# Spreading softmax reciprocals by transfers through DRAM in place of TensorE passes

### Which function is being tuned?

```
q = xn @ wq.T + bq;  k = (xn @ wk.T + bk) * scaling;  v = xn @ wv.T + bv
lepe = depthwise_conv5x5(v, lepe_w) + lepe_b
qr, kr = theta_shift(q, sin, cos), theta_shift(k, sin, cos)   # per head
qk = einsum('bnlm', qr, kr) + mask                             # 12 x 1024 x 1024 for each image
attn = softmax(qk, axis=-1)
out = einsum('bnlm,bnmd->bnld', attn, v) + lepe
return x + out @ wo.T + bo
```

### What was edited?

For the first three groups of a step VectorE writes the 128x4 reciprocals into the first columns of a 128x32 tile and transposes it in 32x32 blocks; SyncE stores the four useful rows of each block into a 4x128 scratch in DRAM (four transfers) and reads them back, each row spread over 64 partitions (two transfers), into `inv_sb`. VectorE multiplies `pv` with `inv_sb`. The fourth group keeps the old way. `inverse_rows` and `inverse_spread` are SyncE's, `inverse_out` is ScalarE's, the matmuls are TensorE's, `inverse` and `attended` are VectorE's.

```diff
+TURN = 32
-        rowrec = sb("rowrec", [P, NQ], fp32)
+        rowrec = sb("rowrec", [P, NG], fp32)
+        rec_in = sb("rec_in", [P, TURN], fp32)
+        rec_turned = sb("rec_turned", [P, TURN], fp32)
+        inv_sb = sb("inv_sb", [P, GQ], fp32)
...
+            def inverse_rows(t, g):
+                sp.wait_ge(s_turned, t * (NG - 1) + (g + 1))
+                sp.sem_inc(s_gate, 1)
+                sp.wait_ge(s_att, t * NG + g + FREE)
+                for a in range(P // TURN):
+                    sp.dma_start(r_scr[:, a * TURN:(a + 1) * TURN],
+                                 rec_turned[a * TURN:a * TURN + NG, :]).then_inc(s_rscr, 16)
+
+            def inverse_spread(t, g):
+                sp.wait_ge(s_rscr, (t * (NG - 1) + (g + 1)) * 16 * (P // TURN) + FREE)
+                for h in range(2):
+                    sp.dma_start(inv_sb[h * HD:(h + 1) * HD, :].rearrange("c (u p) -> c u p", p=P),
+                                 r_scr.rearrange("(u h) p -> h u p", h=2)[h].unsqueeze(0).to_broadcast([HD, 2, P])
+                                 ).then_inc(s_spread, 16)
...
                     sp.dma_start(mask_sb[:, i % NMASK, :], mask[j * 2 + i % 2, i // 2]).then_inc(s_mask[i % NMASK], 16)
+                    if i in (7, 11, 15):
+                        inverse_rows(t, (i - 7) // 4)
+                    if i in (8, 12):
+                        inverse_spread(t, (i - 8) // 4)
...
+                inverse_spread(t, NG - 2)
...
-                def inverse_out(g):
-                    act.wait_ge(s_pv, t * NG + (g + 1) + FREE)
-                    if g == 0:
-                        act.wait_ge(s_otlo, t + FREE)
-                    nc.scalar.activation(attended_of(j)[:, g * GQ:(g + 1) * GQ], pv[:, 1, :], ACT.Copy).then_inc(s_inv, 1)
+                def inverse_out():
+                    act.wait_ge(s_pv, t * NG + NG + FREE)
+                    act.wait_ge(s_otlo, t + FREE)
+                    nc.scalar.activation(attended_of(j)[:, (NG - 1) * GQ:NG * GQ], pv[:, 1, :], ACT.Copy).then_inc(s_inv, 1)
...
-                    pe.wait_ge(s_rec, t * NG + (g + 1))
-                    for u in range(2):
-                        for h in range(2):
-                            at = NG * g + 2 * u + h
-                            mm = nc.tensor.matmul(pv[h * HD:(h + 1) * HD, 1, u * P:(u + 1) * P],
-                                                  rowrec[:, at:at + 1].to_broadcast([P, HD]), ident[:],
-                                                  start=True, stop=True)
+                    if g == NG - 1:
+                        pe.wait_ge(s_rec, t + 1)
+                        for u in range(2):
+                            for h in range(2):
+                                at = 2 * u + h
+                                mm = nc.tensor.matmul(pv[h * HD:(h + 1) * HD, 1, u * P:(u + 1) * P],
+                                                      rowrec[:, at:at + 1].to_broadcast([P, HD]), ident[:],
+                                                      start=True, stop=True)
                     mm.then_inc(s_pv, 1)
...
                 def inverse(g):
                     dve.wait_ge(s_exp, t * NQ + NG * (g + 1) + FREE)
-                    nc.vector.reciprocal(rowrec[:, NG * g:NG * g + NG], rowsum[:, NG * g:NG * g + NG]).then_inc(s_rec, 1)
+                    sums = rowsum[:, NG * g:NG * g + NG]
+                    if g == NG - 1:
+                        dve.wait_ge(s_pv, t * NG + FREE)
+                        nc.vector.reciprocal(rowrec[:], sums).then_inc(s_rec, 1)
+                        return
+                    n = t * (NG - 1) + (g + 1)
+                    dve.wait_ge(s_rscr, (t * (NG - 1) + g) * 16 * (P // TURN) + FREE)
+                    nc.vector.reciprocal(rec_in[:, 0:NG], sums).then_inc(s_recin, 1)
+                    dve.wait_ge(s_recin, n)
+                    nc.vector.transpose(rec_turned[:], rec_in[:]).then_inc(s_turned, 1)
 
                 def attended(g):
-                    dve.wait_ge(s_inv, t * NG + (g + 1))
-                    nc.vector.tensor_tensor(attended_of(j)[:, g * GQ:(g + 1) * GQ], pv[:, 0, :],
-                                            attended_of(j)[:, g * GQ:(g + 1) * GQ], ALU.mult).then_inc(s_att, 1)
+                    own = attended_of(j)[:, g * GQ:(g + 1) * GQ]
+                    if g == NG - 1:
+                        dve.wait_ge(s_inv, t + 1)
+                    else:
+                        dve.wait_ge(s_pv, t * NG + (g + 1) + FREE)
+                        dve.wait_ge(s_spread, (t * (NG - 1) + (g + 1)) * 32)
+                    nc.vector.tensor_tensor(own, pv[:, 0, :], own if g == NG - 1 else inv_sb[:], ALU.mult).then_inc(s_att, 1)
...
-    nc = bacc.Bacc("TRN2", target_bir_lowering=False, num_devices=1, dynamic_dma_scratch_size=1024)
+    nc = bacc.Bacc("TRN2", target_bir_lowering=False, num_devices=1, dynamic_dma_scratch_size=128)
+    r_scr = nc.dram_tensor("r_scr", (NG, P), fp32, kind="Internal").ap()
```

More of the change, by code:

```diff
@@ L65, with conv_preact @@
 COL_LB, COL_K, COL_Q, COL_V, COL_O, NCOL = TAPS, TAPS + 1, TAPS + 2, TAPS + 3, TAPS + 4, TAPS + 5
-def conv_preact(nc, xt, w3, wo, cols_in, mask, sin_in, cos_in, ident_in, gavg_in, sign_in, out, w_scr):
+def conv_preact(nc, xt, w3, wo, cols_in, mask, sin_in, cos_in, ident_in, gavg_in, sign_in, out, w_scr, r_scr):
     with ExitStack() as top:
@@ L71, in conv_preact @@
         prepare(nc, g, xt, w3, wo, cols_in, sin_in, cos_in, ident_in, gavg_in, sign_in, w_scr)
-        main(nc, g, xt, mask, gavg_in, out, w_scr)
+        main(nc, g, xt, mask, gavg_in, out, w_scr, r_scr)
 class Shared:
@@ L324, in _, with main @@
                                            ALU.mult, ALU.subtract).then_inc(w_lo, 1)
-def main(nc, shared, xt, mask, gavg_in, out, w_scr):
+def main(nc, shared, xt, mask, gavg_in, out, w_scr, r_scr):
     g = shared
@@ L403, in main @@
         s_rec = sem("s_rec")
+        s_recin = sem("s_recin")
+        s_turned = sem("s_turned")
+        s_rscr = sem("s_rscr")
+        s_spread = sem("s_spread")
         s_inv = sem("s_inv")
@@ L521, in _ @@
             sp.wait_ge(s_wkq, 16 * (B * NT + 2))
+            sp.wait_ge(s_spread, 32 * (NG - 1) * B * NT)
         @block.gpsimd
@@ L528, in rotate_sin @@
                 nc.gpsimd.tensor_tensor(kq_swap[:, n, :], kq_swap[:, n, :], sin_sb[:], ALU.mult).then_inc(s_rsin, 1)
-            pool.wait_ge(s_ready, 4)
+            pool.wait_ge(s_ready, 5)
             for n in range(2):
@@ L572, in _ @@
         def _(act):
-            act.wait_ge(s_ready, 4)
+            act.wait_ge(s_ready, 5)
             def own_biases(p, jn):
@@ L645, in step @@
                 for i in range(NQ + 5):
-                    if i in INVERSE_AT:
-                        inverse_out(INVERSE_AT[i])
+                    if INVERSE_AT.get(i) == NG - 1:
+                        inverse_out()
                     if LAG <= i < NQ + LAG:
@@ L777, in values @@
                         for h in range(2):
-                            nc.tensor.matmul(pv[h * HD:(h + 1) * HD, 0, :], v_nat[:, k, h, :],
+                            mm = nc.tensor.matmul(pv[h * HD:(h + 1) * HD, 0, :], v_nat[:, k, h, :],
                                              p_turned[:, g % 2, h, k, :], start=(k == 0), stop=(k == NK - 1))
@@ L845, in _ @@
         def _(dve):
-            for free in (s_min, s_res, s_pv, s_t, s_ev, s_ota, s_att, s_exp, s_othi, s_otlo, s_add, *s_store):
+            for free in (s_min, s_res, s_pv, s_t, s_ev, s_ota, s_att, s_exp, s_othi, s_otlo, s_add, s_rscr, *s_store):
                 dve.sem_inc(free, FREE)
@@ L849, in _ @@
             nc.vector.memset(v_pad[:], 0.0).then_inc(s_ready, 1)
+            nc.vector.memset(rec_in[:], 1.0).then_inc(s_ready, 1)
             dve.wait_ge(s_const, 16 * (NCONST + 1))
@@ L853, in _ @@
             nc.vector.tensor_scalar(sin_sb[:], sin_sb[:], sign[:, 0:1], None, ALU.mult).then_inc(s_ready, 1)
-            dve.wait_ge(s_ready, 4)
+            dve.wait_ge(s_ready, 5)
             def rotate_cos(p, n):
@@ L1021 @@
     w_scr = nc.dram_tensor("w_scr", (NT + 2, P, 3, NT, 2, P), fp16, kind="Internal").ap()
+    r_scr = nc.dram_tensor("r_scr", (NG, P), fp32, kind="Internal").ap()
     conv_preact(nc, d["xt"], d["w3"], d["wo"], d["cols"], d["mask"], d["sin"], d["cos"], d["ident"], d["gavg"],
-                d["sign"], out, w_scr)
+                d["sign"], out, w_scr, r_scr)
     r = run_bass_kernel_spmd(nc, [{f"{k}_in": v for k, v in arrays.items()}], core_ids=[0])
```

### Where does the old version spend its time?

The page is one execution under the profiler, slowest core; times in us unless marked ns, Lnnn a source line. Parts: engine busy times, 40 slices in busy tenths (PEclk is TensorE's granted clock), DMA queues, the critical chain, the costliest instruction groups (busy, mean ns, idle before and its releaser), DMA issues.

```text
span 4005.2 us, 74026 instructions
## 1 busy us (share of the span) xinstructions
PE 3837.4 (96%) x24560; PEld 2230.3 (56%) x24560; DVE 3121.1 (78%) x3300; ACT 2950.1 (74%) x3943; POOL 2320.7 (58%) x868
## 2 busy tenths in 40 slices
PE   3999999999999999999999999999999999999999
PEld 1555555555555555555545555556555565555555
DVE  4798858989489894988849888588965889669885
ACT  3787858878487884878748887578866887678884
POOL 1566636667266672657726576366754666456663
PEclk9999999999999999999999999999999999999999
DMA  7655545555555455555555554555545555465554
GB/s 279 208 170 164 169 151 205 172 169 167 167 185 171 163 175 175 173 178 168 160 183 163 179 167 144 202 178 175 162 144 197 174 173 158 148 213 172 170 164 134
DMA packets 222360, 698.10 MB, mean 174 GB/s; under 512 B 30400, under 2 KB 30656, under 8 KB 217792
## 3 DMA queue, kind: packets, MB, share of 16 engines
q1 hardware_dynamic: 208192, 668.67, 51.3%
q10 hardware_dynamic: 13824, 25.17, 1.6%
HBM read 530.67 MB, written 34.60 MB: 141 GB/s over the span
## 4 chain that ended last, share of the span: by engine, by line
PE 76%; issue 9%; DVE 6%; ACT 4%; DMA 1%; SPq 1%; POOL 0%; DVEq 0%; ACTq 0%; POOLq 0%
PE pj L719 24%; PE pv L778 15%; PE ps L758 14%; PE pt L766 13%; PE ps L823 8%; DVE dw L903 3%; DVE ps L937 2%; PE pv L786 2%; ACT prob L653 1%; ACT p_turned L618 1%; PE ps L731 1%; ACT tap L634 1%; PE pv L169 1%; DMA out_t<-out_sb 1%; ACT kq L583 0%
## 5 line engine op out<-in xcount | busy, mean ns | idle before, releaser
L563 POOL TENSOR_TENSOR dw_all<-dw_all,tap 128x1024 f32<-128x1024 f32 x576 | 1588.6, 2758 | 692.7 <-ACT tap L634 675.4
L719 PE MATMUL pj<-x,w_sb 128*128 128x512 f16 x5292 | 1281.7, 381 | 54.7 <-DMA w_sb<-w_scr 40.7
L937 DVE CUSTOM_DVE_ANT_0 ps<-ps,mask_sb 128x1024 f32<-128x1024 f32 x768 | 940.6, 1225 | 414.0 <-PE ps L758 268.7
L903 DVE SCALAR_TENSOR_TENSOR dw<-v_pad,dw_cols,dw 128x1024 f32<-128x1024 f32 x480 | 1060.1, 2208 | 3.1
L653 ACT ACTIVATE prob<-ps,neg_max 128x1024 f32<-128x1024 f32 x768 | 856.5, 1115 | 212.0 <-DVE neg_max L937 204.6
L618 ACT ACTIVATE p_turned<-pt 128x1024 f32<-128x1024 f32 x768 | 786.9, 1025 | 218.8 <-PE pt L766 216.4
L778 PE MATMUL pv<-p_turned,v_nat 128*64 128x256 f32 x6144 | 783.8, 393 | 64.1 <-DVE o_split L914 50.2
L719 PEld LDWEIGHTS pj<-x,w_sb 128*128 128x128 f16 x5292 | 487.1, 98 | 636.9 <-issue 150.8
L766 PEld LDWEIGHTS pt<-ident,prob 128*128 128x128 f32 x6144 | 712.7, 141 | 174.3 <-issue 52.6
L766 PE MATMUL pt<-ident,prob 128*128 128x128 f32 x6144 | 801.3, 273 | 6.2 <-ACT p_turned L618 5.9
L634 ACT ACTIVATE tap<-v_pad,dw_cols 128x1024 f32<-128x1024 f32 x672 | 788.4, 1173 | 2.0 <-POOL dw_all L563 2.0
(11 more groups left out here) (79 smaller groups left out, 2630.8 us busy)
## 6 DMA issues: line engine op xcount, KB each, us to landing
mask_sb<-mask_in SPq DMA_DIRECT2D x768, 512.0 KB, 3.5
kq_swap<-kq SPq DMA_DIRECT2D x196, 256.0 KB, 2.4
w_sb<-w_scr SPq DMA_DIRECT2D x50, 768.0 KB, 4.5
x<-xt_in SPq DMA_DIRECT2D x18, 1536.0 KB, 9.7
k_hihi<-kq_swap SPq DMA_DIRECT2D x196, 128.0 KB, 2.3
k_lolo<-kq_swap SPq DMA_DIRECT2D x196, 128.0 KB, 2.4
q_stack<-kq_swap SPq DMA_DIRECT2D x196, 128.0 KB, 2.3
x_res<-xt_in SPq DMA_DIRECT2D x96, 256.0 KB, 2.9
```

Of the source, the lines that this page charges most:

```text
L563: nc.gpsimd.tensor_tensor(dw_all[:], tap[:, 0] if k == 1 else dw_all[:], dw[:] if k == DW_AT else tap[:, n % 2], ALU.add).then_inc(s_add, 1)
L719: mm = nc.tensor.matmul(pj[:], w_sb[:, n, k, s, :], g.xn[buf][:, k, m, h * HALF:(h + 1) * HALF], start=(y == 0), stop=(y == PER - 1))
L903: ins = nc.vector.scalar_tensor_tensor(image, src, dw_cols[:, w:w + 1], image, ALU.mult, ALU.add)
L937: nc.vector.tensor_tensor_reduce(out=ps[:, i % 2].rearrange("p a n -> p (a n)"), in0=ps[:, i % 2].rearrange("p a n -> p (a n)"), in1=mask_ ...
```

### How fast was the old version?

| | |
|---|---|
| median of 3 runs | 4005.8 us (4003.38 to 4010.9) |
| profiled execution, its span | 4007.02 us, 4005.2 us |
| granted TensorE clock | 0.994 |
| TensorE matmuls busy | 3837.4 us (96%), 24560 instructions |
| VectorE busy | 3121.1 us (78%) |
| ScalarE busy | 2950.1 us (74%) |
| GpSimd busy | 2320.7 us (58%) |
| DMA | 698.10 MB, mean 174 GB/s |

### What happened to the run time?

About level: a run takes 0.44% more time than it did.

The changed kernel takes 4024.8 us (median of 5 runs, 4019.8 to 4027.1) against 4006.0 us for the kernel before on the same chip (4003.4 to 4011.6): 1.0044 times as long, with a 95% interval of 1.0031 to 1.0056. It is slower, by about 18 us. The profiled execution, the fastest of the five, has a span of 4018.1 us, 12.9 us more than before, and a mean granted clock of 0.985 where it was 0.994.

What follows compares the result with a forecast made beforehand. TensorE was taken to bound the kernel where the change acts; 78 us of removed passes, less 10 us and 5 us at waits for VectorE, gave 63 us gained and 3943 us, range 3915 to 3990 us.

Steps and rivals of the forecast that it cites:

- removed TensorE work: Eight short passes of line 786, taken out of 144 of 192 groups at 0.54 us of TensorE each: 78 us.
- 15 us for places where TensorE waits for VectorE: Two charges against the 78 us: 10 us at the wait for line 914's product, 5 us where VectorE is late.
- the 0.54 us of the third group: Before TensorE's wait for line 914's product, 18 times: the saving only lengthens the wait, 10 us, if VectorE is late.
- 5 us for VectorE's lateness: VectorE's 144 added transposes, perhaps 0.3 us each, 43 us off the path; 5 us charged where VectorE is late.
- The round trip hides: Through DRAM: rows leave at slot 7, spread at slot 8, product at slot 9; small transfers land in 2.3 to 2.4 us.
- The forecast's way to a slower kernel: Sync queue waits for rows and issues masks late: 1 us for each of 144 groups, about 4070 us; slower chance 10%.
- not six: On the sync queue: six issues more per step were said to fit, the queue being idle.
- the slot it read its 4 us from: VectorE's slots between rows leaving, spread and product were taken to last about 4 us each.
- 0.3 us was allowed: VectorE's 128x32 transpose with its wait, guessed from the 0.166 us reciprocal of 128x4: perhaps 0.3 us each.

### Why was the prediction wrong?

The forecast was 3943 us: the 4006 us before, less 78 us of removed TensorE work, plus 15 us for places where TensorE waits for VectorE. Measured were 4024.8 us.

**The price of the removed work was right where TensorE sets the pace.** The forecast took 0.54 us of TensorE for each of 144 groups, 78 us. The 16 plain steps (the 2nd and 3rd of each image's six) got 1.45 and 1.86 us shorter, 26.5 us for the 26 us that 16 x 3 x 0.54 gives.

**The step that failed was what happens where TensorE waits for VectorE.** The forecast let the 0.54 us of the third group lengthen the wait for that group's product in 18 places (10 us) and gave 5 us for VectorE's lateness, 63 us gained in all. It had no term for a change in the order in which the other engines' work meets. What happened instead: in the 4th and 5th step of every image, which also normalise the next image, the change made the product itself later. Ahead of it VectorE does three taps (terms of the depthwise convolution), while GpSimd adds up taps whose products ScalarE makes behind TensorE's last transposes. In the 4th step looked at closely, TensorE came to these transposes 0.88 us earlier, counted from the start of VectorE's taps, ScalarE and GpSimd followed, and the addition started 6.39 us after the taps instead of 7.27 us, ahead of the third tap. The taps took 10.15 us for 8.19 us. In the mean of the 16 places TensorE then waited 6.1 us for 3.1 us, its clock fell to 1.2 GHz, the last group's product took 6.1 us for 4.6 us, and VectorE, which needs it, stood still for 1.9 us. These steps became 3.1 and 3.5 us longer, 52.4 us together. This is the main cause of the slowdown: 52.4 us lost here, against 26.5 us gained in the plain steps and 13.0 us in the first and last steps of the images, are the 12.9 us by which the span grew.

It was tested four ways. With one VectorE tap moved behind the product in those 16 steps the changed kernel took 3978 us instead of 4025 us, and the same move in the kernel before did nothing (4007 against 4006 us). With ScalarE's last tap product made 1.9 us later, and the programs of VectorE and TensorE untouched, the taps were back at 8.18 us and the kernel took 3987 us. With TensorE's wait filled by matmuls nobody uses the product came as late as ever, the clock stayed at 2.4 GHz, and the kernel took 3987 us. The third group put back on TensorE left the collision where it was and took 4031 us, outside what was expected of it. Each of the two cures that took 3987 us leaves the other half of the trouble in place (a last product of 5.5 us on the mean with the tap product later, taps of 10.17 us with the wait filled), and in both VectorE's standing still falls from 1.9 to 0.1 us: the loss needs a product that is late and a clock that is low.

VectorE and GpSimd hold each other up for whole instructions: a tap of 1.27 us ends only after the addition ahead of it, and an addition that comes second is stretched, to 3.15 us. The Trainium skill, SBUF — State Buffer, section "SBUF: two separate sides", says that the two share a port pair under an exclusive lock, that it matters for a VectorE operation with two inputs in SBUF, and that whichever starts first keeps it for the instruction. The traces agree: a tap reads two SBUF tiles, and a start 0.88 us earlier of one addition turned the order round.

The clock needs its own sentence, since by the run with the filled wait the changed kernel would have been about 34 us faster without its fall. It isn't all new: in the kernel before, waits of 2.8 to 3.3 us were followed by a last product of 3.67 us in 7 of the 16 places and of 5.2 to 5.4 us in 9; what decides between the two no run shows. After waits of 6.1 us it took 5.2 to 6.5 us in all 16. The Trainium skill, TensorE: Matmul & The Clock Gate, section "HAM oscillation — how this bites in real kernels", describes a matmul kernel that runs its work at half clock behind waits that recur in each turn of its loop; here the granted clock of 0.75 and 0.65 in the stretches of the wait and the product agrees with it.

**Even with the third tap out of the way 63 us weren't there.** With one tap moved in both kernels the change is worth 28.8 us (4007.1 against 3978.3 us). The spans of the two traces differ by 31.9 us, and 26.3 us of that are the 16 plain steps. In the 4th and 5th steps VectorE has work without a gap from the last reduction to the copy of the values, 16.1 us from the start of the taps in the kernel before and 16.2 us in the changed one with the tap moved, so a faster TensorE only waits elsewhere: 1.65 us for that copy in 9 of 16 places. The forecast charged the waits where it saw them and took the gain of all the other steps as free of VectorE. The first and last steps of the images gave 0.7 and 0.9 us each where 1.6 us was forecast; what holds them wasn't followed up.

**The round trip hides, as forecast.** VectorE never stood still before the product with `inv_sb` (0.0 us idle before it), the spread landed in 2.9 us, and VectorE's wait for masks grew by 11 us, 91.5 to 102.1 us. The forecast's way to a slower kernel was that SyncE, standing still until the rows have landed, issues masks late, at 1 us for each of 144 groups. SyncE did stand still for 136.9 us, but VectorE waited for masks only 11 us longer. Without transfers and transposes at all the kernel was slower still, 4051 us, with the collision unchanged. Two figures of that part of the forecast were off without harm: a step has 18 transfers more and not six (six for each of three groups), and the slot it read its 4 us from lasts 4.6 us. A transpose took 0.21 us, and 0.25 us with the wait, where 0.3 us was allowed. What stays open is why the kernel without the round trip is slower than the changed one; its trace shows more collisions (all taps 1091 us against 974 us) and 8 new waits of 2.4 us in the first steps of the images.

### What carries over to other kernels?

Before work is taken off the engine that sets the pace, look at the places where that engine waits for another one: there it gains nothing, a longer wait can bring the clock down, and the engines that follow it can change their order against those that don't. Where VectorE and GpSimd both work in SBUF, ask which instruction starts first in the stretch just ahead of the value that is waited for, and put that value's instruction ahead of work that can be delayed. A total can't show this: VectorE's taps took 86 us less in the whole kernel after the change, and 2 us more in the 16 places that counted.

### What did the runs show of the hardware?

- A shift of 0.88 us in the start of one GpSimd addition made three VectorE taps last 10.15 us instead of 8.19 us.
- After a wait of TensorE of 5.9 to 6.3 us the last product took 5.0 to 6.7 us, and so it did after one of 4.1 to 4.2 us; after one of 2.8 to 3.3 us it took 3.67 us in 16 of 32 places and 5.2 to 5.4 us in the others; after one of 0.5 us it took 3.67 us in all 16.
- 24 matmuls that compute nothing (5.35 us in a wait of 6.1 us, 16 times) made the kernel about 34 us faster.
